# First routing of a layered model worked chunk by chunk inside the last layer steps

### Which function is being tuned?

```python
# x: (1, 4096, 256) float32; layernorm of the input first
def layer(x, p):                       # 4 of them
    x = x + attention(layernorm(x))    # quaternion products of q, k, v; a filter; projection
    h = layernorm(x)
    return x + gelu(h @ fw + fb) @ mw + mb
x = x0 + layers(layernorm(x0))
# first routed stage (the one the change is about)
n = layernorm(x)
probs = softmax(n @ router_w + router_b)          # 8 experts
gate, idx = max(probs), argmax(probs)
x = x + gate * (n @ expert_w[idx] + expert_b[idx])
# u/v stage: rms norm, silu(u), silu(v), product, projection, + its input
x = x + attn1(layernorm(x))
# second routed stage: 8 experts of 256 x 1024 x 256 with relu
n = layernorm(x)
x = x + gates * expert_mlp[idx2](n)
```

### What was edited?

The first routing leaves the second block and is worked in the last steps of the layers. As soon as a chunk's last residual add is done, GpSimd adds the input to it in place, and moments, norm, transposes, logits, choice, ranks and scatter of the chunk are placed between the fc, mproj and normalization work of groups 30 and 31 on each engine. x has 260 columns a row now, so that it takes the norm factors, gate and token number, and the rows are scattered from x itself; `pay1` is gone. Router constants, expert weights and the u/v weights are loaded during the last steps, into parts of the area where the weights of the last experts come later. The last two steps of TensorE, ScalarE and VectorE are written out in an order of their own (in step NG + 1 the fc of group 30 stands between the r and back matmuls of group 31, for instance). In `tail` the small loads of the u/v stage stand behind the fill of order1, and the loading of late expert weights waits for the second tables one expert earlier.

```diff
+            def constants():
+
+                sp.wait_ge(s["qkv_pe"], 6 * NG)
+                for i, (w, b) in enumerate((("L0_ffn_router_w", "L0_ffn_router_b"), ("L1_ffn_Wr", "L1_ffn_br"))):
+                    small_in(r_["rw"][:, i, :, :], d[w].rearrange("(k p) n -> p k n", p=P), "consts_in")
+                    small_in(r_["rb"][:, i, :], d[b].partition_broadcast(P), "consts_in")
+                small_in(r_["prio"], d["c_prio"].partition_broadcast(P), "consts_in")
+                small_in(r_["region"], d["c_region"].partition_broadcast(P), "consts_in")
+                small_in(r_["slot_no"], d["c_slot"].partition_broadcast(P), "consts_in")
+                small_in(r_["token"], d["c_token"], "consts_in")
+                small_in(r_["low"], d["c_low"], "consts_in")
+
+            def weights():
+
+                ew_x = r_["ew"].rearrange("p k (x n) -> p k x n", x=NX)
+                for k in range(EH):
+                    sp.dma_start(ew_x[:, k], d["L0_ffn_expert_w"][:, k * P:(k + 1) * P, :].rearrange("x p n -> p x n")).then_inc(late["ew_in"], 16)
+                for i, name in enumerate(("L1_attn_u_w", "L1_attn_v_w")):
+                    sp.dma_start(r_["uv_whole"][:, i], d[name].rearrange("(k p) n -> p k n", p=P)).then_inc(late["uv_in"], 16)
+                sp.wait_ge(s["back_pe"], 2 * NG)
+                sp.dma_start(r_["eb"].rearrange("p x n -> p (x n)"),
+                             d["L0_ffn_expert_b"].rearrange("x n -> (x n)").partition_broadcast(P)).then_inc(late["eb_in"], 16)
 
...
+            sp.wait_ge(s["ham_step"], OPS * NG)
+            for c in range(NC):
+                after(sp, s["added"], c - 1)
+                sp.dma_start(r_["x0"][:, c % 2], x_in[:, c]).then_inc(s[f"x0_{c % 2}"], 16)
+                if c == 1:
+                    weights()
 
...
             def t2(g):
                 after(pe, s["n2_act"], g + 1)
-                after(pe, s["res2"], 2 * g)
+                if g == NG - 1:
+                    pe.wait_ge(s["res1"], 2 * NG)
+                else:
+                    after(pe, s["res2"], 2 * g)
...
+            def turn_a(c):
+                pe.wait_ge(s["rows_a"], c + 1)
+                after(pe, s["evac_a"], c)
+                if c == 0:
+                    pe.wait_ge(s["ham_step"], OPS * NG)
+                for e in range(EH):
+                    for t in range(CT):
+                        mm = pe.transpose(bank[e][:, t * P:(t + 1) * P], r_["rows_a"][:, c % 2, t, e * P:(e + 1) * P], ident[:, :])
+                mm.then_inc(s["turned_a"], 1)
+
+            def logits_a(c):
+                if c == 0:
+                    pe.wait_ge(s["consts_in"], 16 * 9)
+                pe.wait_ge(s["evac_a"], c + 1)
+                after(pe, s["expd_a"], 2 * c - 1)
+                for t in range(CT):
+                    for k in range(EH):
+                        mm = pe.matmul(bank[2][:, NX * t:NX * t + NX], r_["xt_a"][:, c % 2, k, t * P:(t + 1) * P],
+                                       r_["rw"][:, 0, k, :], start=(k == 0), stop=(k == EH - 1))
+                mm.then_inc(s["logits_a"], 1)
+
+            def ranks_a(c):
+                if c == 0:
+                    pe.wait_ge(s["pool2"], 4)
+                pe.wait_ge(s["picked_a"], c + 1)
+                after(pe, s["part_a"], c)
+                picked = r_["pick"].rearrange("p t x -> p (t x)")
+                pe.matmul(bank[3][:, 64:64 + NX * CT], r_["low"], picked, start=True, stop=True)
+                pe.matmul(bank[3][:, 96:96 + NX * CT], r_["ones"], picked, start=True, stop=True).then_inc(s["ranks_a"], 1)
+
+            def route(k):
+                if 0 <= k - 2 < NC:
+                    ranks_a(k - 2)
+                if 0 <= k - 1 < NC:
+                    logits_a(k - 1)
+                if k < NC:
+                    turn_a(k)
+
             pe.wait_ge(s["ident_in"], 16)
             bias_columns()
-            for n in STEPS:
+            for n in range(-3, NG + 1):
                 if on(n):
                     qkv(n, 0)
                     qkv(n, 1)
@@ -454,6 +568,38 @@
                     mp(n, 0)
                     mp(n, 1)
 
+            n = NG + 1
+            t2(NG - 2)
+            r(NG - 1)
+            for f in range(FC // 2):
+                fc(n, f)
+            back(NG - 1)
+            route(0)
+            for f in range(FC // 2, FC):
+                fc(n, f)
+            route(1)
+            t2(NG - 1)
+            route(2)
+            mp(n, 0)
+            route(3)
+            mp(n, 1)
+            route(4)
+            n = NG + 2
+            for f in range(FC // 2):
+                fc(n, f)
+            route(5)
+            for f in range(FC // 2, FC):
+                fc(n, f)
+            route(6)
+            mp(n, 0)
+            ranks_a(5)
+            logits_a(6)
+            mp(n, 1)
+            turn_a(7)
+            ranks_a(6)
+            logits_a(7)
+            ranks_a(7)
...
+            def norm_a(c):
+                act.wait_ge(s["small_a"], c + 1)
+                after(act, s["turned_a"], c - 1)
+                for t in range(CT):
+                    now = x[:, CT * c + t, :]
+                    ins = A(r_["rows_a"][:, c % 2, t, :], now[:, 0:E], ACT.Identity, scale=now[:, E + 1:E + 2], bias=now[:, E:E + 1])
+                ins.then_inc(s["rows_a"], 1)
+
+            def evac_a(c):
+                act.wait_ge(s["turned_a"], c + 1)
+                after(act, s["logits_a"], c - 1)
+                for e in range(EH):
+                    ins = A(r_["xt_a"][:, c % 2, e, :], bank[e], ACT.Copy)
+                ins.then_inc(s["evac_a"], 1)
+
+            def exp_a(c):
+                act.wait_ge(s["expd_a"], 2 * c + 1)
+                A(r_["ex"], r_["lg"], ACT.Exp).then_inc(s["expd_a"], 1)
+
+            for n in range(-3, NG + 1):
...
+            high2(NG - 2)
+            for f in range(FC // 2):
+                gelu(NG - 2, f)
+            norm_a(0)
+            norm_a(1)
+            evac_a(0)
+            for f in range(FC // 2, FC):
+                gelu(NG - 2, f)
+            act.wait_ge(s["rs2_pool"], NG)
+            act.wait_ge(s["t2_pe"], 2 * (NG - 1))
+            norm(NG - 1, 2, lambda t: xn[:, t, :], "n2_act")
+            evac_a(1)
+            norm_a(2)
+            high2(NG - 1)
+            exp_a(0)
+            evac_a(2)
+            norm_a(3)
+            exp_a(1)
+            evac_a(3)
+            norm_a(4)
+            exp_a(2)
+            evac_a(4)
+            norm_a(5)
+            exp_a(3)
+            for f in range(FC // 2):
+                gelu(NG - 1, f)
+            evac_a(5)
+            exp_a(4)
+            for f in range(FC // 2, FC):
+                gelu(NG - 1, f)
+            norm_a(6)
+            evac_a(6)
+            exp_a(5)
+            exp_a(6)
+            norm_a(7)
+            evac_a(7)
+            exp_a(7)
...
+            def add_in(c):
+                pool.wait_ge(s[f"x0_{c % 2}"], 16 * (c // 2 + 1))
+                pool.wait_ge(s["res2"], 2 * (3 * NC + c + 1))
+                V.tensor_tensor(xc[:, c], xc[:, c], r_["x0"][:, c % 2], ALU.add).then_inc(s["added"], 1)
+
+            def small_a(c):
+
+                now = slice(CT * c, CT * c + CT)
+                pool.wait_ge(s["moments_a"], c + 1)
+                done(V.tensor_scalar(r_["ve_a"][:, now], r_["mv_a"][:, now, 1], EPS, 0.0, ALU.add, ALU.add))
+                done(V.tensor_tensor(x[:, now, E + 1], r_["ve_a"][:, now], r_["half"][:, 0, :], ALU.pow))
+                done(V.tensor_tensor(r_["sc_a"][:, now], x[:, now, E + 1], r_["mv_a"][:, now, 0], ALU.mult))
+                V.tensor_scalar(x[:, now, E], r_["sc_a"][:, now], -1.0, 1.0, ALU.mult, ALU.mult).then_inc(s["small_a"], 1)
+
+            def send_a(c):
+                pool.wait_ge(s["dest_a"], c + 1)
+                for t in range(CT):
+                    V.indirect_dma_start(order1, bass.IndirectOffsetOnAxis(dest_1[:, CT * c + t:CT * c + t + 1], 0),
+                                         x[:, CT * c + t, :], None, bounds_check=NX * REGION - 1,
+                                         oob_is_err=False).then_inc(late["sent_a"], 16)
+
+            pool.wait_ge(s["qkv_pe"], 6 * NG)
+            for i, v in enumerate((-0.5, 0.5, -1.0)):
+                done(V.memset(r_["half"][:, i, :], v))
+            done(V.memset(r_["ones"], 1.0))
+            add_in(0)
+            add_in(1)
+            small_a(0)
+            small_a(1)
+            add_in(2)
+            rstd(NG - 1, 2)
+            small_a(2)
+            for c in range(3, NC):
+                add_in(c)
+                send_a(c - 3)
+                small_a(c)
+            for c in range(NC - 3, NC):
+                send_a(c)
...
+            def choose_a(c):
+
+                l, p, m = r_["lg"], r_["pick"], r_["mx"]
+                dve.wait_ge(s["logits_a"], c + 1)
+                now = bank[2][:, 0:NX * CT].rearrange("p (t x) -> p t x", x=NX)
```

(158 more changed lines are left out.)

206 lines of the change are left out of this document (60 added, 146 removed).

### What did one profiled run look like?

How to read it: one execution, slowest core, us unless ns; L and a number is a source line. 1 busy time by engine, 2 the same in 40 slices (tenths; PEclk the granted TensorE clock), 3 DMA queues, 4 the chain that set the end, 5 groups by cost and what they waited for, 6 DMA issues and landing times. The chain is left out here.

```text
span 2497.0 us, 30117 instructions
## 1 busy us (share of the span) xinstructions
PE 2177.9 (87%) x8896; PEld 1587.0 (64%) x8897; DVE 1676.9 (67%) x2805; ACT 1260.5 (50%) x2183; POOL 1462.7 (59%) x1133
## 2 busy tenths in 40 slices
PE   4568999999999999999999999884349999399998
PEld 2235676677677677677677667664338888266665
DVE  3687898987998998898898888703325666222222
ACT  4444666665665666665666665222235664133332
POOL 2786678777778777878877877504523565211111
PEclk9769999999999999999999999995569999699999
DMA  5311111112112113112113112005123111511110
GB/s 157 101 47 34 43 59 47 43 59 68 43 39 68 43 38 90 35 43 72 34 43 93 34 43 59 10 26 152 51 71 118 58 51 71 198 49 50 50 46 26
DMA packets 113319, 153.62 MB, mean 62 GB/s; under 512 B 31467, under 2 KB 70143, under 8 KB 112640
## 3 DMA queue, kind: packets, MB, share of 16 engines
q1 hardware_dynamic: 104480, 126.71, 17.0%
q0 software_dynamic: 8704, 25.28, 2.8%
HBM read 82.37 MB, written 25.56 MB: 43 GB/s over the span
## 5 line engine op out<-in xcount | busy, mean ns | idle before, releaser
L420 PE MATMUL bank<-mp_w,hid 128*128 128x256 f32 x2048 | 452.3, 379 | 0.0
L341 PE MATMUL bank<-xt,at_w 128*128 128x512 f32 x768 | 379.8, 634 | 55.4 <-DVE cosv L673 52.6
L420 PEld LDWEIGHTS bank<-mp_w,hid 128*128 128x128 f32 x2048 | 388.7, 190 | 54.4
L747 DVE TENSOR_TENSOR double<-double,tu 128x1024 f32<-128x1024 f32 x320 | 391.9, 1225 | 15.3 <-DVE double L747 1.8
L341 PEld LDWEIGHTS bank<-xt,at_w 128*128 128x128 f32 x768 | 148.5, 201 | 244.4 <-issue 144.2
L468 ACT ACTIVATE cosv<-bank,bt 128x512 f32<-128x512 f32 x192 | 130.6, 680 | 309.9 <-PE bank L341 296.9
L531 ACT ACTIVATE hid<-bank,fcb 128x512 f32<-128x512 f32 x256 | 173.2, 688 | 149.1 <-PE bank L401 148.7
L399 PE MATMUL bank<-xt_hi,fc_hi 128*128 128x512 f32 x512 | 214.7, 419 | 18.4 <-ACT hid L531 10.2
L401 PE MATMUL bank<-xt_hi,fc_lo 128*128 128x512 f32 x512 | 200.4, 391 | 0.0
L400 PE MATMUL bank<-xt_lo,fc_hi 128*128 128x512 f32 x512 | 200.0, 391 | 0.0
L1527 POOL DMA_INDIRECT out<-last,toki x39 | 38.0, 975 | 275.8 <-DVE last L1765 259.3
(11 more groups left out here) (223 smaller groups left out, 4813.4 us busy)
## 6 DMA issues: line engine op xcount, KB each, us to landing
rol<-ring SPq DMA_DIRECT2D x96, 448.0 KB, 3.4
filt<-c_filter SPq DMA_DIRECT2D x32, 512.0 KB, 4.0
w_all<-L_ffn_W SPq DMA_DIRECT2D x8, 1024.0 KB, 6.7
w_all<-L_ffn_W POOLq DMA_DIRECT2D x8, 1024.0 KB, 7.8
rol<-ring SPq DMA_DIRECT2D x192, 32.0 KB, 3.0
in<-order SPq DMA_DIRECT2D x39, 130.0 KB, 2.1
last<-order SPq DMA_DIRECT2D x39, 129.0 KB, 2.1
last<-order SPq DMA_DIRECT2D x39, 128.0 KB, 2.1
```

The source lines that it names most:

```text
L341: mm = pe.matmul(C[i % 2], at_w[:, k, j, P * e:P * e + P], xt1[:, k, :], start=(k == 0), stop=(k == EH - 1))
L420: mm = pe.matmul(D[b][:, t * E:(t + 1) * E], hid[:, f, at:at + P], mp_w[:, f, :], start=False, stop=(t == 1 and f == FC - 1))
L747: V.tensor_tensor(o, i0, i1, f).then_inc(s["ham_step"], 1)
```

### How fast was the old version?

| | |
|---|---|
| median of 3 | 2498.32 us (2494.53 to 2499.14) |
| profiled execution | 2498.8 us, span 2497.0 us |
| TensorE busy | 2177.9 us (87%) |
| VectorE busy | 1676.9 us (67%) |
| ScalarE busy | 1260.5 us (50%) |
| GpSimd busy | 1462.7 us (59%) |
| mean granted TensorE clock | 0.931 |

### Did it help?

Change in run time: -1.3%.

The changed kernel took 2465.62 us (median of 4 runs, 2464.72 to 2468.65), the kernel before 2497.46 us with a fourth run added to its three; the ratio is 0.987 with a 95% interval of 0.9858 to 0.9882. The gain is 32 us; 62 were forecast, and the range (2416 to 2456) did not hold the time.

A forecast was written before the change was run, and what follows sets the result against it. The first routing was a 126 us chain of small hand-offs with nothing saturated; removing it and putting back 61 us gains 65, less 3 for small loads: 2498 - 62 = 2436 us, range 2416 to 2456 in 8 of 10 cases.

The forecast's parts named there:

- what was removed: First routing, last residual add to end of tables: nearly all 126 us go as a stretch; no engine saturated there.
- 31 us for the last layer steps: Last layer steps: 23 us of routing matmuls plus 8 us of stalls put back.
- I estimate 8 us: Last layer steps: stalls from GpSimd and TensorE's in-order waits, 8 us net of what the new step order gives back.
- 23 us of routing matmuls at full clock: Last layer steps: seven of eight chunks of TensorE's routing work, 23 of 26 us at full clock.
- close to what the last two steps leave: Last two layer steps: GpSimd needs 2.35 + 1.8 + 5 us a chunk, near the time available.
- the chain behind the last chunk: After the last residual add: chunk 7's chain about 20 us, then its scatters and the tables 10 us.
- 10 us for scatters and tables: End of the block: chunk 7's four scatters, 1.3 us apart, then tables of 4 us, 10 us together.
- "3 us back" for the small loads: After the tables: next stage's small loads queue between the fills and first fetch of rows, costing 3 us.
- The rival: Last layer steps, experiments' rival theory: TensorE's own routing work lengthens them; 2450 to 2456 us with all edits; no chance given.

The follow-up runs named there:

- all of them mended together: Changed kernel plus GpSimd's add one chunk ahead, exp before norm, gelus of group 31 first, biases' load later, u/v loads during tables, last-stage loads behind fetches: 2439.60 us.
- the order behind the last chunk: Changed kernel with u/v-stage loads issued during the tables, GpSimd's subtraction after the tables, three last-stage loads behind the fetches: 2454.79 us, ratio 0.9823.

### Why was the prediction wrong: a right direction and twice the gain?

**Main cause of the gain.** The kernel became 32 us faster (34 between the two profiles) because the first routing no longer has a stretch of its own. From the last residual add to the tables it took 122.4 us before and 32.8 us after: 89.6 us less, of which the steps ahead gave back 43.7 us, the tables 3.5 us and the first fetch 10.8 us, while the rest of the kernel was 2.3 us shorter. 62 us were forecast. The 28 us between the two are 12.7 us in the last layer steps, 9.9 behind the last residual add and in the tables, and 7.8 before the first fetched rows, less the 2.3.

**Right: what was removed, and that it was mostly waiting.** The forecast removed 126 us (127.4 by the profile before), from the last residual add to the end of the tables, in which TensorE was busy half the time at half clock. The stretch is gone, and the kinds of cost that come back in its place (TensorE's matmuls, the chain of the last chunk, scatters and tables, stalls) were named; their sizes were too small.

**The step that failed: 31 us for the last layer steps, "I estimate 8 us" of stalls among them.** The forecast put 23 us of routing matmuls at full clock and 8 us of stalls there. Measured were 43.7 us: 14.1 us more idle time of TensorE, and 29.6 us more of work. So the stalls were 6.1 us too small and the work 6.6 us.

Two waits make up most of the idle time. ScalarE, which works in order, had the norm of chunk 5 ahead of the gelus of the last group; the norm waited 8.34 us for GpSimd, which had an earlier chunk's four scatters to issue first, and TensorE stood still 10.97 us. The last 1.28 us ahead of those gelus are ScalarE's load of the table for the gelu, since an exp of the routing stood before it; the forecast has no term for that. The other wait: GpSimd's norm factors for the last group stood behind an add whose input was loaded late, behind a 1 MB load and its wait: 3.83 us. The forecast had seen that GpSimd's time a chunk (2.35 + 1.8 + 5 us) is "close to what the last two steps leave", but took the waits as 8 us without laying the orders of the engines side by side.

The work was put at full clock. After each of the two waits the granted clock was 0.50, and there a chunk's logits took 3.56 us instead of 1.93. The routing matmuls took 29.0 us (15.1 + 9.3 + 2.6 + 2.0 by their groups) instead of 23, and parts of the layers' own matmuls ran at half clock too. This part is not mended by mending the waits: with all of them mended together TensorE's idle time in the steps fell from 20.6 us to 9.5, but its work stayed at 91.4 us, against 91.0, and the routing's at 28.7, since the granted clock still fell without a long stall ahead of it. Why it fell there stays open.

With the gelus alone put ahead of that norm the kernel took 2460.28 us, 5.3 us less than the changed one with its 2465.62; with the 1 MB load alone put later, 2464.09 us; with GpSimd's add one chunk ahead of its small steps and the exp before the norm, 2463.26 us. The intervals of these three ratios overlap that of the changed kernel, but the trace of each shows the wait that it aimed at gone or shorter. Mending one wait mostly showed the next one.

**Too small: the chain behind the last chunk.** From the end of the last residual add to the end of the tables 30 us were forecast and 40.6 measured. Some 3 us were chunk 7's small steps standing behind chunk 4's scatters; with those scatters put ahead of chunk 7's add (and in the other chunks behind the small steps) it took 29.7 us instead of 32.8 to the tables. 3.2 us lie between the last scatter's end (1749.84) and the first instruction of the next block, where the forecast's 10 us for scatters and tables (5 and 4 by its own figures) left 1. And 3.6 us were a collision: VectorE's multiply of two tiles took 4.07 us instead of 0.48 while GpSimd subtracted 128x2048 values. With GpSimd's subtraction held until the tables were done it took 0.48 us again, and the tables 4.9 us instead of 8.5. The other 2 us are spread over the chain.

The Trainium skill, page "SBUF — State Buffer", section "Who interferes with whom", says that a VectorE instruction with two SBUF inputs contends with a GpSimd instruction that reads SBUF, and that a tensor_reduce never does on trn2. The trace agrees: 4.07 us for the multiply, and 0.48 us, as before, for the reduction that ran inside the same GpSimd instruction.

**Too small: "3 us back" for the small loads.** It was 10.8 us, from the tables to the first fetched rows. The issue of the eight loads alone took 6.7 us (1772.11 to 1778.81). The fetch began 7.6 us behind the issue of the fills, and 2.6 before the change, when it waited for the fills alone: 5.0 us more. What the loads leave in the queue, which the forecast leaves out, cost 5.4 more: the fetch's issue took 5.82 us instead of 0.38 behind the last load, 32 KB in 4-byte pieces (9169 transfers of under 512 B between 1777 and 1790 us, and 643 in the same window with it moved away). With that load and two others moved behind the fetches the kernel took 2462.25 us, since the fetch then landed 7.19 us after its issue, where other fetches take 2.1, behind 512 KB of weights. With the five loads of weights and biases issued while the tables were worked out, the other three moved, and GpSimd's subtraction behind the tables, it took 2454.79 us, 10.8 us less than the changed kernel, and the first rows came 15.3 us after the tables, as before the change (15.4).

The Trainium skill, page "DMA: Bandwidth & Descriptors", section "Specifications", names 512 B as the least transfer for line rate. In this trace the 4-byte pieces kept the transfer engines 90% busy or more at 4 to 14 GB/s for some 3 us, where they moved up to 312 GB/s just before.

**The rival.** That TensorE's own routing work made the steps long would have been a reason to expect no gain there from any order. With all waits mended together (the order behind the last chunk too) the same matmuls ran and took as long, but the steps took 100.9 us instead of 111.6, and the kernel took 2439.60 us. That is 26 us less than the changed kernel, and a ratio of 0.9762 to the kernel before, which took 2501.04 us beside it: 61 us, nearly the 62 that were forecast. So 26 of the 30 us that are missing by the medians were waits and queues that another order removes. The work is the exception: its 6.6 us above the forecast are still there. That the steps then come to what was forecast (33 us on top of 67.9, where 31 were forecast) is luck in part, since 3 us more idle time, not 8, make up for 30 us of work, not 23. What stays open is how far each single wait counts in the steps: alone they gave 5.2, 3.4 and 1.1 us there, together 10.7, and profiles of the same code differ by 2.6. Where the 2.3 us behind the first rows came from was not tried either.

### What carries over to other kernels?

Work that is moved into a full stretch costs more than its busy time there: every engine takes it in order, so write down for each engine what stands behind the moved instruction, and put the work that the bottleneck waits for (here the gelus and the norm factors of the last group) ahead of anything that waits for another engine. Do not price the moved work at full clock only: here it took 29.0 us where 23 were forecast, and 28.7 when the waits were gone. Look also at what a moved instruction makes of its new neighbours: an exp between gelus costs ScalarE a table load of 1.28 us at each change, on the way to what TensorE waits for. For a transfer that ends a chain, look at what is queued ahead of it, pieces and bytes, and use the time in which the issuing engine waits anyway.

### What did the runs show of the hardware?

- A short conversion seems to be held up by GpSimd as well: VectorE's conversion of 4 destinations per partition, 0.17 us elsewhere, took 3.08 us and ended with GpSimd's add of 128x1024 values (timeline of the kernel with the scatters behind the small steps, where the add ran from 1656.11 to 1658.49). The same was seen twice more (2.98 us at 1669.11 in that kernel, 2.77 us at 1659.51 in the one with the add one chunk ahead). It began ahead of the add each time, and no run took the add away, so the cause is not shown.

```profile
1655.44 3.08 DVE L1039 CAST dest<-w_all 128x4 int32<-128x4 f32 x1
```

- ScalarE loads a table when it changes between gelu and exp: five loads of 1.28 us in the last layer steps of the changed kernel (1641.03, 1680.40, 1691.78, 1693.33 and 1704.24), and a single one from 1595 to 1850 us before the change.
- An issue of a transfer can be held: 5.82 us for a fetch whose issue took 0.38 us before the change, behind a load of 32 KB in 4-byte pieces. Timeline of transfers in the kernel after, 1777 to 1790 us, in 40 slices of a third of a us (DMA is the tenths of busy time):

```profile
DMA  0000003457998999999999999975684385077048
GB/s 0 0 1 0 0 13 108 148 196 237 312 298 241 219 154 112 14 10 10 8 8 9 9 8 6 4 3 2 87 246 70 61 179 176 0 144 256 10 90 253
```

- TensorE's clock after a stall: after 3.83 us of idle time the granted clock was 0.50 from 1637 to 1645, though the 12 us before the stall were fully busy at 1.00; after 10.97 us it was 0.50 until 1686. A long stall is not needed for it: with all waits mended it was 0.66 in the mean from 1640 to 1650, where the longest idle time was 2.10 us.
